# Experts' logits from eight columns beside the value and output weights, and preparation products in halves

## What was changed

- Eight columns that lead straight to the experts' logits are put beside the value weights and beside the output weights (`wide1`, 136 columns). Weights for them are made at the start of layer 1 on TensorE, ScalarE and GpSimd. The logits are then the sum of the two products' extra columns, scaled by the token's 1/deviation, plus a bias; the token transposes, their copy and the routing product are gone.
- The key, query, value and output products are each made in two halves, in two steps; `xbo` has two buffers. In the first batch the values go to `unit[2]`.
- The order between the steps, VectorE's order and GpSimd's order over a batch are new.

The core of the diff:

```diff
-            keep_busy(40)
+            def gate_weights():
+                setup = unit[1][:, 0, :]
+                pe.wait_ge(gated_done, 1)
+                nc.tensor.matmul(setup[:, 0:EXPERTS], center_mat[:], gated[:], start=True, stop=True)
+                nc.tensor.matmul(setup[:, EXPERTS:2 * EXPERTS], columns[:, 1:2].to_broadcast([P, P]), gateT[:],
+                                 start=True, stop=True).then_inc(setup_ready, 1)
+                keep_busy(4)
+                pe.wait_ge(setup_copied, 3)
+                gate_in = wide1[:, 0, P:WIDE]
+                nc.tensor.matmul(setup[0:RANK, 2 * EXPERTS:3 * EXPERTS], loraB[:, 3, :], gate_in, start=True, stop=True)
+                nc.tensor.matmul(setup[:, 3 * EXPERTS:4 * EXPERTS], columns[:, 2:3].to_broadcast([P, P]), gate_in,
+                                 start=True, stop=True).then_inc(setup_ready, 1)
+                keep_busy(4)
+                pe.wait_ge(setup_copied, 4)
+                nc.tensor.matmul(setup[:, 4 * EXPERTS:5 * EXPERTS], w1[:, 3, :], gate_in, start=True, stop=False)
+                nc.tensor.matmul(setup[:, 4 * EXPERTS:5 * EXPERTS], loraA[:, 3, :], gateB[:], start=False, stop=True) \
+                    .then_inc(setup_ready, 1)
+            keep_busy(4)
+            pe.wait_ge(setup_copied, 2)
+            gate_weights()
+            keep_busy(24)
             pe.wait_ge(abs_all_done, 1)
-            pe.wait_ge(setup_copied, 2)
             nc.tensor.matmul(misc[:, 0:P], abs_all[:].to_broadcast([P, P]), ident[:], start=True, stop=True) \
                 .then_inc(abs_row_ready, 1)
...
+            def project(b, n, half):
+                if half == 0:
+                    pe.wait_ge(x2T_copied, b + 1)
+                    if n == 0 and early(b, 2) and not early(b, 1):
+                        pe.wait_ge(part_done[1][1], b + 1)
+                    elif n == 0 and not early(b, 1):
+                        pe.wait_ge(attn_done, HALVES * (b - 1))
+                dst = misc if n else work(b, 1)
+                cols = slice(half * SEQ // 2, (half + 1) * SEQ // 2)
+                last = nc.tensor.matmul(dst[:, cols], w1T[:, n, :], x2T[:, cols], start=True, stop=True)
+                if half:
+                    last.then_inc(qk_ready[n], 1)
+            def values_at(b, half):
+                return unit[2][:, half, 0:2 * WIDE] if early(b, 1) else misc[:, 0:2 * WIDE]
+            def values(b, half):
+                if early(b, 1):
+                    pe.wait_ge(setup_copied, 3)
+                elif half:
+                    pe.wait_ge(v1_part_copied, 2 * b + 1)
                 else:
                     pe.wait_ge(bound_max, b + 1)
-                for t in range(NT):
-                    last = nc.tensor.matmul(work(b, 1)[:, t * P:(t + 1) * P], x2T[:, t * P:(t + 1) * P], w1T[:, 2, :],
-                                            start=True, stop=True)
-                last.then_inc(v1_ready, 1)
+                for i in range(2):
+                    t = 2 * half + i
+                    last = nc.tensor.matmul(values_at(b, half)[:, i * WIDE:(i + 1) * WIDE], x2T[:, t * P:(t + 1) * P],
+                                            wide1[:, 0, :], start=True, stop=True)
+                last.then_inc(v1_part_ready, 1)
...
+            def project_out(b, half):
+                if half:
+                    pe.wait_ge(y1_part_done, 2 * b + 1)
+                else:
+                    pe.wait_ge(setup_copied, 5)
+                    pe.wait_ge(attnT_copied, b + 1)
+                for i in range(2):
+                    t = 2 * half + i
+                    last = nc.tensor.matmul(misc[:, i * WIDE:(i + 1) * WIDE], attnT[:, t * P:(t + 1) * P], wide1[:, 1, :],
                                             start=True, stop=True)
-                last.then_inc(proj_ready, 1)
...
             def between(b, par, v):
                 post, prep, ahead = not is_first(b), not is_last(b), not near_last(b)
-                if v == 1 and prep:
+                if v == 0 and prep:
                     turn_x2(b + 1, 1 - par)
-                elif v == 2 and prep:
-                    project(b + 1, 1)
-                elif v == 3 and prep:
-                    project(b + 1, 0)
-                elif v == 4 and post:
+                elif v in (1, 2) and prep:
+                    project(b + 1, 1, v - 1)
+                elif v == (3 if prep else 2) and post:
                     turn_out(b - 1, HALVES - 1)
-                elif v == 5 and post:
+                elif v in (4, 5) and prep:
+                    project(b + 1, 0, v - 4)
+                elif v == (6 if prep else 3) and post:
                     turn_attn(b - 1)
-                elif v == 6 and post:
-                    project_out(b - 1)
-                elif v == 7 and prep:
-                    bound_scores(b + 1)
-                elif v == 8 and prep:
-                    values(b + 1)
+                elif v in ((7, 8) if prep else (4, 5)) and post:
+                    project_out(b - 1, v - 7 if prep else v - 4)
                 elif v == 9 and ahead:
                     turn_xq(b + 2)
-                elif v == 10:
+                elif v == 10 and ahead:
+                    feed(b + 2)
+                elif v == 11 and prep:
+                    bound_scores(b + 1)
+                elif v in (12, 13) and prep:
+                    values(b + 1, v - 12)
+                elif v == 14 and prep:
                     turn_out(b, 0)
-                elif v == 11 and post:
-                    turn_tokens(b - 1)
-                elif v == 12 and post:
-                    route(b - 1)
-                elif v == 13 and ahead:
-                    feed(b + 2)
-                elif v == 14 and post:
+                elif v == 12 and is_last(b):
+                    count(b - 1)
+                elif v == 13 and is_last(b):
+                    turn_out(b, 0)
+                elif v == 15 and post and prep:
                     count(b - 1)
...
                     keep_busy(8)
                     pe.wait_ge(norm_b["moments_done"], BATCH)
-                    keep_busy(14)
-                    pe.wait_ge(z_done, BATCH)
-                    turn_tokens(b)
-                    route(b)
+                    keep_busy(20)
                     count(b)
                     keep_busy(8)
                     pe.wait_ge(slot_done, BATCH)
...
-            def copy_values(b, par):
+            def copy_values(b, par, half):
                 if is_first(b):
                     dve.wait_ge(ground_done, 2)
-                dve.wait_ge(v1_ready, b + 1)
+                    dve.wait_ge(setup_copied, 4)
+                dve.wait_ge(v1_part_ready, 2 * b + half + 1)
                 wait(dve, pv_done, GROUPS * NT * (b - 1))
-                src = work(b, 1).rearrange("p (t h d) -> p t h d", t=NT, d=HD)
+                bank_ = unit[2][:, half, 0:2 * WIDE] if early(b, 1) else misc[:, 0:2 * WIDE]
+                tiles = slice(2 * half, 2 * half + 2)
+                both = bank_.rearrange("p (t c) -> p t c", c=WIDE)
+                src = both[:, :, 0:P].rearrange("p t (h d) -> p t h d", d=HD)
                 for g in range(GROUPS):
-                    last = nc.vector.tensor_copy(group_columns(v1, par, g, 0, HD), src[:, :, g * HPG:(g + 1) * HPG])
-                last.then_inc(v1_copied, 1)
+                    nc.vector.tensor_copy(group_columns(v1, par, g, 0, HD)[:, tiles], src[:, :, g * HPG:(g + 1) * HPG])
+                nc.vector.tensor_tensor(x2_logit[:, par, tiles, :], both[:, :, P:WIDE],
+                                        bo_logit[:].unsqueeze(1).to_broadcast([P, 2, EXPERTS]), ALU.add) \
+                    .then_inc(v1_part_copied, 1)
...
-            def finish_attn(b):
-                dve.wait_ge(proj_ready, b + 1)
+            def add_attn(b, par, half):
+                dve.wait_ge(proj_part_ready, 2 * b + half + 1)
                 dve.wait_ge(xbo_done, b + 1)
-                wait(dve, x3_done, b)
-                nc.vector.tensor_tensor(xbo[:], misc, xbo[:], ALU.add).then_inc(y1_done, 1)
-                dve.wait_ge(y1_done, b + 1)
-                y = row_view(xbo[:], P)
-                norm_measure(dve, norm_b, y, b + 1)
+                both = misc[:, 0:2 * WIDE].rearrange("p (t c) -> p t c", c=WIDE)
+                tiles = slice(2 * half, 2 * half + 2)
+                nc.vector.tensor_tensor(raw_logit[:, tiles, :], both[:, :, P:WIDE], x2_logit[:, par, tiles, :], ALU.add) \
+                    .then_inc(raw_done, 1)
+                y = row_view(xbo[:, par, :], P)[:, tiles, :]
+                nc.vector.tensor_tensor(y, both[:, :, 0:P], y, ALU.add).then_inc(y1_part_done, 1)
+            def measure_attn(b, par):
...
+            def logits(b):
+                dve.wait_ge(attn_rstd_done["t"], b + 1)
+                dve.wait_ge(raw_done, 2 * (b + 1))
```

(172 more changed lines are left out.)

95 lines of the change are left out of this document (53 added, 42 removed).

## The computation

```python
# x: (8, 512, 128)
x = layernorm(x + attention0(x))                      # one head, causal
x = layernorm(x + int8_linear(x))
# third: LoRA projections with W' = W + B @ A / 16, 16 heads of 8
q, k, v = (split_heads(lora_linear(x, ...)) for ... in "qkv")
o = softmax(q @ k.T * 8 ** -0.5) @ v
x = layernorm(x + lora_linear(o, Wo, Ao, Bo, bias=bo))
# fourth
tokens = layernorm(x) * gamma + beta
logits = tokens @ gate_weight.T                       # (4096, 8)
top1 = argmax(logits); weight = softmax(logits)[top1]
rank = position of the token among its expert's tokens; keep = rank < 256
h = gelu(dispatched tokens @ wi); combined = weight * keep * (h @ wo)
out = layernorm(x + (x + combined))
```

## Baseline

| | before |
|---|---|
| median of 3 runs (lowest to highest) | 468.84 us (468.21 to 471.51) |
| profiled execution: its time, its span | 469.2 us, 467.4 us |
| busy: PE, DVE, ACT, POOL | 406.6, 264.2, 306.1, 136.5 us |
| share of the span: PE, DVE, ACT, POOL | 87%, 57%, 65%, 29% |
| PE instructions, DVE instructions | 3026, 937 |

### One profiled run, no edit

One profiled execution on the slowest core, in us unless ns is written; L12 is line 12 of the kernel. 1 busy time (PEld: TensorE's weight loads), 2 busy tenths in 40 slices (PEclk: granted clock), 3 DMA queues, 4 the chain that ended last, 5 costly groups with the idle time before them and its releaser, 6 DMA issues.

```text
span 467.4 us, 9325 instructions
## 1 busy us (share of the span) xinstructions
PE 406.6 (87%) x3026; PEld 209.9 (45%) x3026; DVE 264.2 (57%) x937; ACT 306.1 (65%) x412; POOL 136.5 (29%) x175
## 2 busy tenths in 40 slices
PE   5999999863888898999999899899899799689990
PEld 4778787642222243243243233233233233477980
DVE  0377776755243577478476578577567155520552
ACT  2656574001798888889888888888888998012330
POOL 6021122123000122522522513513413322640675
PEclk9999999987799999999999999999999999979995
DMA  7492000026596196196196087088086000005850
GB/s 207 106 314 66 22 0 2 2 107 117 99 186 82 45 180 94 65 196 105 67 195 105 28 202 116 33 193 125 17 208 111 12 1 25 4 25 117 230 167 31
DMA packets 38315, 46.83 MB, mean 100 GB/s; under 512 B 7632, under 2 KB 28004, under 8 KB 36464
## 3 DMA queue, kind: packets, MB, share of 16 engines
q1 hardware_dynamic: 36208, 42.99, 42.9%
q0 software_dynamic: 2048, 3.07, 2.0%
HBM read 28.26 MB, written 20.02 MB: 103 GB/s over the span
## 4 chain that ended last, share of the span: by engine, by line
PE 62%; DVE 10%; issue 9%; ACT 8%; SPq 5%; POOL 3%; DMA 2%; POOLq 0%; DVEq 0%; ACTq 0%
PE pv L870 18%; PE unit L836 10%; ACT probs L1541 7%; PE misc L731 4%; PE unit L997 3%; PE unit L555 3%; PE unit L616 2%; PE unit L594 2%; PE misc L764 2%; PE misc L776 2%; PE misc L793 2%; PE misc L739 2%; SPq L387 2%; DMA oT<-in_L_attn_x 2%; PE unit L603 1%
## 5 line engine op out<-in xcount | busy, mean ns | idle before, releaser
L1541 ACT ACTIVATE probs<-unit 128x1024 f32<-128x1024 f32 x256 | 246.1, 1021 | 51.9 <-PE unit L836 49.1
L870 PE MATMUL pv<-probs,v 128*32 128x512 f32 x1024 | 138.2, 608 | 0.8 <-issue 0.6
L836 PE MATMUL unit<-stack_q,stack_k 32*128 32x512 f32 x512 | 66.1, 502 | 26.7 <-ACT probs L1541 18.0
L836 PEld LDWEIGHTS unit<-stack_q,stack_k 32*128 32x128 f32 x512 | 25.2, 184 | 80.5 <-issue 78.4
L1668 POOL DMA_INDIRECT dispatch<-rows,slot x32 | 32.4, 1012 | 27.5 <-DVE slot L1334 15.3
L870 PEld LDWEIGHTS pv<-probs,v 128*32 128x32 f32 x1024 | 20.7, 108 | 33.7 <-issue 29.1
L1652 POOL TENSOR_TENSOR rstd_t<-eps_t,half_power 128x4 f32<-128x4 f32 x8 | 8.4, 1055 | 91.2 <-DVE eps_b L1255 91.2
L555 PE MATMUL unit<-ident,identb 128*128 128x256 bf16 x230 | 29.3, 287 | 1.2 <-DVE abs_all L1109 0.4
L1041 DVE TENSOR_REDUCE neg_max<-unit 128x1 f32<-128x128 f32 (+3 forms) x32 | 15.6, 487 | 18.7 <-PE unit L595 18.0
L555 PEld LDWEIGHTS unit<-ident,identb 128*128 128x128 bf16 x230 | 23.1, 103 | 6.3 <-DVE norm_f_moments L283 0.6
L290 POOL TENSOR_SCALAR norm_f_eps<-norm_f_moments 128x4 f32<-128x4 f32 x8 | 1.8, 226 | 77.4 <-DVE norm_f_moments L283 77.4
(11 more groups left out here) (194 smaller groups left out, 647.4 us busy)
## 6 DMA issues: line engine op xcount, KB each, us to landing
stack_k<-parts_dram_k SPq DMA_DIRECT2D x56, 128.0 KB, 5.3
stack_q<-parts_dram_q SPq DMA_DIRECT2D x56, 128.0 KB, 8.6
parts_dram_k<-parts_k SPq DMA_DIRECT2D x8, 512.0 KB, 2.8
parts_dram_q<-parts_q SPq DMA_DIRECT2D x8, 512.0 KB, 2.8
dispatch<-empty_row SPq DMA_DIRECT2D x1, 2080.0 KB, 13.8
oT<-in_L_attn_x SPq DMA_DIRECT2D x8, 256.0 KB, 4.6
wi<-in_L_ffn_wi SPq DMA_DIRECT2D x8, 256.0 KB, 3.4
wo<-in_L_ffn_wo SPq DMA_DIRECT2D x8, 256.0 KB, 3.3
```

The source lines that it names most:

```text
L836: last = nc.tensor.matmul(score_bank(par, u, j), stack_k[rows, par, g, mt * P:(mt + 1) * P], stack_q[rows, par, g, :], start=True, stop=no ...
L870: last = nc.tensor.matmul(pv[QUAD * j:QUAD * (j + 1), :], v1[:, par, mt, g * HPG + j, :], probs[:, (2 * v + j // 2) % DEPTH, j % 2, :], st ...
L1541: nc.scalar.activation(probs[:, w % DEPTH, :, :], unit_of(par, w)[:], ACT.Exp).then_inc(exp1_done, 1)
```

## Timing with the edit

Change in run time: +6.8%.

The kernel became slower: 500.94 us median (500.23 to 502.34, 4 runs) against 468.52 us (467.71 to 471.51, 4 runs) of the kernel before beside it, a ratio of 1.068 (95% interval 1.063 to 1.074). The profiled execution took 500.23 us, its span is 498.4 us against 467.4.

A forecast was written before the change was run, and what follows sets the result against it. The prediction took TensorE's uneven load, not its sum, to bound the time in the middle batches. Its terms were 468.8 - 10 - 2 + 3.3 - 2 - 1.5, or 456.5 us, range 447 to 466.

The forecast's parts named there:

- Each batch in the middle was to gain 1.7 us: Middle batches: net gain after VectorE gives back much of the 3.6 us; 1.7 us a batch, 10 over six.
- If nothing else waited: Middle batches: with no other waits, a batch would fall to about 32.8 us, 3.6 less.
- The heavy steps even out: Middle batches: four heavy products cut in two, about 1.6 us of TensorE work removed; ScalarE's idle was about 4.3 us.
- VectorE's late copy makes TensorE wait: Values' first half copied after moments and expert choice, second half waits: 2 us a batch there and near batch's end.
- The new weights at the start cost 3.3 us: Layer 1's start: three round trips from about 85.6 us, 24 fillers; scale's product near 91 instead of 87.68.
- The value product beside the splits gives back 2 us: Start of layer 1: the value product running beside the splits regains 2 us of the 3.3 lost.
- The end gains 1 to 2 us: Kernel's end: logits skip turning, copy and routing, but tokens and rows precede the assignment; 1 to 2 us gained.
- The first and the last batch add 2 us of gain: First and last batches: 2 us of gain on top of the 10 over six batches.
- The strongest way to slower: VectorE's new order stalls TensorE over 4 us each batch, start's 3.3 us stay: 472 us; slower had chance 0.09.

## Looking back

### Why the prediction was wrong

The forecast was 456.5 us, faster by 12 (its terms add up to 456.6); measured were 500.9, slower by 32. Each batch in the middle was to gain 1.7 us; over seven batches each lost 3.7 in the mean. Point by point:

- **What failed: "If nothing else waited", with VectorE as the only thing that waits.** The prediction followed TensorE, ScalarE and VectorE through a batch and left out the way of the queries and keys through DRAM, though the change puts the query product from one whole step into the fourth and fifth. The main cause of the outcome lies there. The split queries go out 13.0 us after the preparation of the next batch starts instead of 7.3. The loads of keys and queries behind them still take 19 us and now land 0.1 to 3.0 us after TensorE has run dry. Its next matmul comes another 1.6 to 1.8 us later, behind a flag read and two branches, and the half clock that follows stretches the next steps. The seven stops come to 22.1 us, and the seven batches became 25.8 us longer. With the key and query products made whole and early again, their two splits together, and nothing else changed back, the kernel took 479.8 instead of 500.9 us, and the seven batches 253.5 instead of 274.5. With the transfer cut in half for six batches and the computation's order untouched, it took 485.6 us (one run) and the stops of those batches were gone, while the same cut in the kernel before was worth 2.5 us.
- **The heavy steps even out: right in kind.** A batch was to fall by 3.6 us, from 36.4, if nothing waited. The 36.4 us were a window a little longer than a batch (36 instructions on ScalarE, where the seven batches have 33 each): by the starts of the exponentials the seven took 35.5 us in the mean before. In batch 5 the twelve steps from the third to the fourteenth took 24.4 us instead of 26.8, by the starts of the exponentials, so 2.4 us came. The last two steps rose from 4.5 to 8.4 us and the first two, at half clock, from 3.7 to 5.3: 38.1 instead of 35.0 us.
- **VectorE's late copy makes TensorE wait: right, 1.7 us a batch at the second half of the values (8.5 in five).** But it wasn't what set the time. With the first half of the values copied ahead of the choice of expert, and nothing else changed, that wait fell to 0.9 us, the kernel took 502.8 us, and the wait for the loads at six batch ends grew from 18.7 to 26.7 us (profile of an execution of 508.9 us). With the loads early alone the seven batches took 253.5 us; with the copy moved and the weights made later as well, 248.0.
- **The new weights at the start cost 3.3 us: right place, mis-sized.** The three round trips between TensorE and ScalarE that make the weights began at 85.9 us, close to the forecast 85.6, but TensorE had stood idle for 3.05 us ahead of them and its clock fell to half; the trips took 4.1 us and the 24 fillers 3.95 instead of 2.7. The product behind them, for the scale of the int8 layer, started at 93.8 us, not 91: 6.1 us late. With the weights made later the kernel was 7.2 us faster (493.8 us). The Trainium skill ("TensorE: Matmul & The Clock Gate", section "HAM oscillation — how this bites in real kernels") describes a loop that waits for a DMA in every tile and so starts each tile at the low clock. The trace agrees: a wait for the loads, with a stop of 1.7 to 4.8 us, ends each of the seven batches, and the clock stands at 0.5 (1.2 GHz) at the latest 0.7 us after the first scores behind it.
- **The value product beside the splits gives back 2 us: wrong.** From the scale's product to the first exponential it is 27.6 us before (87.7 to 115.3) and 27.5 after (93.8 to 121.3). The first scores wait for the same transfer, which starts with the splits and not with the values: TensorE stands idle from 115.4 us, the last piece that these scores need lands at 118.4, and they run at 120.4.
- **The end gains 1 to 2 us: about 0.6 came** (72.0 to 71.4 us behind the last exponential).
- **The first and the last batch add 2 us of gain: wrong.** The first took 39.5 us instead of 35.7, with a stop of 4.8 us at its end, the last 31.2 instead of 31.4.
- **The strongest way to slower** was named as VectorE's stalls of over 4 us a batch, 472 us. The stalls were there in size, but more of them came through the transfer (22.1 us at the seven batch ends) than through VectorE (8.5 us in five batches), and they also brought the clock down: its mean over the seven batches was 0.92 instead of 0.98.

What stays open: with all three causes undone, value and output products still in halves and the routing product gone, the kernel took 467.9 us against 469.1, and TensorE's 5 us less of work in seven batches became no less time. In batch 5 of that kernel the third to fourteenth step took 25.7 us instead of 26.8, but the last two took 5.5 instead of 4.5 and the first two 4.2 instead of 3.7. What lengthens these four steps was not found; the hand-overs to VectorE are a guess. It was not tried to keep all four products in halves with the queries earlier, nor to load the keys as soon as they are stored.

### What to carry to other kernels

When a product is moved to a later step, follow its result to its last reader, through every store and load, and set the latest start against the transfer's length as the profile has it; here 19 us had 3 us of slack, and the move used up about 6. Look at what else stands behind the late one in the queue's code: here the keys' store went out 6 us earlier and their loads stood behind the queries' store. A stop of TensorE is paid twice when the clock falls behind it: the two steps behind the stops took 1.2 to 2.8 us more than before the change, with the loads early only 0.1 to 0.6. And taking away a wait ahead of a fixed landing is worth nothing until the landing moves: find the one that ends last before mending the one that has a name in the profile.

### What was not expected of the hardware

- The clock fell from 2.4 to 1.2 GHz while or just after TensorE stood idle: at 85.6 us, when it had idled since 82.8, at 198.2 us, idle since 195.7, at 392.8 us, idle since 390.5, and at four other batch ends 0.3 to 0.7 us after the first matmul behind the stop. At the end of batch 3 it fell at 273.3 us, while TensorE worked, 1.8 us behind a stop of 1.75 us for VectorE's copy; the stop for the loads came behind it and was the shortest, 1.7 us.
- A wait for a DMA with a flag read and two branches behind it costs more than the wait: 1.75 us passed from the last landing (236.8 us) to the first matmul (238.55 us), and 1.6 to 1.8 us at each of the seven batch ends. Where the loads were early, at 187.2 us in the kernel before, TensorE idled 0.40 us at the same place.
- An engine idle under "issue" ahead of the first product of a batch was a wait for loads; the profile gave it no name, and the DMA's slices with the queue's rows found it.
